# Layer 0 in 21 full chunks instead of 24, gated before the down product, and the last rounds of layer 3 dealt anew

### What is the reference?

```python
probs = jax.nn.softmax(hidden_states @ router_w.T)          # 8 experts
mask = rank < sampled_k[..., None]                          # 1 to 6 experts a token
scores = jnp.where(mask, probs, 0.0)
for e in range(E):                                          # E, I = 8, 336
    g = jnp.einsum('bsh,ih->bsi', hidden_states, gate_w[e])
    u = jnp.einsum('bsh,ih->bsi', hidden_states, up_w[e])
    y = jnp.einsum('bsi,hi->bsh', silu(g) * u, down_w[e])
    out = out + scores[..., e:e + 1] * y
```

### What was edited?

The 2,688 inner units of layer 0 stand in 21 chunks of 128. A chunk takes 16 units of each of the eight experts, so that row p of a chunk belongs to expert p // 16 and the gates of a group, transposed once, hold for every chunk. The up weights are read where they lay, with a step of 21 elements between columns; the down weights are loaded in 21 transfers instead of one. VectorE multiplies the u product by the transposed gates (ScalarE's copy goes), one Y gathers all chunks of a group, and VectorE adds it to x once. A group's layer 0 work starts four steps earlier, over two trips. The tiles of round 9's segment are dealt over seven slots instead of five and those of the last over three instead of four; the last gathers of groups 4 to 6 move by a slot and each waits for one tile's result.

```diff
-TRIP = CHUNKS[0]
+TRIP = CHUNKS[0] * ROWS[0] // P
+LEAD = 4
...
-        9: (132, 137), 10: (137, 141)}
+        9: (132, 139), 10: (139, 142)}
+DEALT = {0: [1] * 20 + [4, 5, 5, 4, 4], 1: [2, 2, 3, 1, 3, 3, 2, 2, 2] + [1] * 22, 9: [2, 2, 2, 2, 3, 3, 4]}
+DEALT_FROM = {0: OVER - 1, 1: -9, 9: 132}
...
-GATHERS |= {S: [(1, g, s, range(T)) for g in groups for s in range(2)] for S, groups in ((135, [4, 5]), (139, [6]), (143, [7]))}
+GATHERS |= {136: [(1, g, s, range(T), FIRST[9] + 5 + 2 * T * (g - 4) + T * s) for g in (4, 5) for s in range(2)],
+            140: [(1, 6, s, range(T), FIRST[10] + 6 + T * s) for s in range(2)],
+            143: [(1, 7, s, range(T), None) for s in range(2)]}
...
+        wg_by, wu_by = (w[:, :, :].rearrange("p c r -> p (c r)").rearrange("p (r c) -> p c r", c=TRIP) for w in (wg, wu))
...
+        gateT = [ytmp[:, k, :, :].rearrange("p t d -> p (t d)") for k in range(2)]
+        gates = x2T[:, 2, :]
...
-                group0 = trip + 1 if trip + 1 < GROUPS else None
+                layer0 = [(trip + 1, s + LEAD), (trip + 2, s + LEAD - TRIP)]
...
-            sp.dma_start(wd[0:ROWS[0], :, :], d["wd0"]).then_inc(rest_loaded, 16)
+            for j in range(SHARE):
+                c, row = divmod(j * TRIP, ROWS[0])
+                some = min(TRIP, ROWS[0] - row)
+                down = d["wd0"].rearrange("r (e c) o -> c e r o", e=EXPERTS)
+                sp.dma_start(wd[j::SHARE, 0:some, :], down[c, :, row:row + some, :]).then_inc(rest_loaded, 16)
+                if some < TRIP:
+                    sp.dma_start(wd[j::SHARE, some:TRIP, :], down[c + 1, :, 0:TRIP - some, :]).then_inc(rest_loaded, 16)
...
+            def turn_gates(g):
+                pe.wait_ge(gates_done[0].sem, gates_done[0].at(0, g, 1))
+                for t in range(T):
+                    mm = pe.transpose(B4[:, t, :], gates[:, t * P:(t + 1) * P], ident)
+                mm.then_inc(gates_psum.sem, 1)
...
-                    pe.matmul(up[b][0:ROWS[0], :], w[:, i, :], x2T[:, g % 2, :], start=True, stop=True)\
+                    pe.matmul(up[b][:, :], w[:, i, :], x2T[:, g % 2, :], start=True, stop=True)\
...
-                if c == 0:
-                    pe.wait_ge(y_read.sem, y_read.at(0, g, e))
+                if i == 0:
+                    pe.wait_ge(x_added.sem, x_added.at(0, g, 0))
                 for t in range(T):
-                    mm = pe.matmul(Y4[:, t, :], hid[0:rows, i % HRING, t * P:(t + 1) * P], wd[0:rows, i, :],
-                                   start=(c == 0 and t == 0), stop=(c == PER_UNIT[0] - 1), skip_group_check=True)
+                    mm = pe.matmul(Y4[:, t, :], hid[:, n % HRING, t * P:(t + 1) * P], wd[:, i, :],
+                                   start=(i == 0 and t == 0), stop=(i == TRIP - 1), skip_group_check=True)
...
+                if s == 24:
+                    act.wait_ge(gates_psum.sem, gates_psum.at(0, g, 1))
+                    act.activation(gateT[g % 2], B[:, :], ACT.Copy).then_inc(gateT_done.sem, 1)
...
-                act.activation(uc[0:rows, i % 2, :], up[b][0:rows, :], ACT.Copy).then_inc(up_read[b].sem, 1)
...
+                    dve.tensor_copy(gates.rearrange("p (c k) -> p c k", k=SHARE),
+                                    own[:, 544:576].unsqueeze(2).to_broadcast([P, T * EXPERTS, SHARE]))                        .then_inc(gates_done[0].sem, 1)
...
+                dve.tensor_tensor(uc[:, n % 2, :], up[b][:, :], gateT[g % 2], ALU.mult).then_inc(up_read[b].sem, 1)
...
-            def weigh_expert(g, e):
...
-                dve.tensor_tensor(ytmp[:, e % 2, :, :], Y4[:, :, :],
-                                  gates[:, g % 2, :, e].unsqueeze(2).to_broadcast([P, T, P]), ALU.mult)\
-                    .then_inc(y_read.sem, 1)
+            def add_experts(g):
+                dve.wait_ge(y_ready.sem, y_ready.at(0, g, 1))
+                dve.tensor_tensor(x[:, g, :, :], x[:, g, :, :], Y4[:, :, :], ALU.add).then_inc(x_added.sem, 1)
...
+                    if tile:
+                        pool.wait_ge(tile_y, tile + t)
                     pool.indirect_dma_start(
...
-            def add_expert(g, e):
```

More of the change, by code:

```diff
@@ L49 @@
 CHUNKS = [a * b for a, b in zip(PER_UNIT, UNITS)]
+SHARE = P // EXPERTS
+REST = 16 * (3 + SHARE + 2)
 LAG = 2
@@ L52 @@
 BANKS = 4
-TRIP = CHUNKS[0]
+TRIP = CHUNKS[0] * ROWS[0] // P
+LEAD = 4
 OVER = 4
+ENDING = 28
 GATE_SCALE = [0.5, 1.0, 0.25, 1.0]
@@ L124 @@
             for S in range(121, 121 + 2 * T)}
-GATHERS = {S: [(i, g, k // T, [k % T]) for i, g, k in some] for S, some in GATHERS.items()}
-GATHERS |= {S: [(1, g, s, range(T)) for g in groups for s in range(2)] for S, groups in ((135, [4, 5]), (139, [6]), (143, [7]))}
+GATHERS = {S: [(i, g, k // T, [k % T], None) for i, g, k in some] for S, some in GATHERS.items()}
+GATHERS |= {136: [(1, g, s, range(T), FIRST[9] + 5 + 2 * T * (g - 4) + T * s) for g in (4, 5) for s in range(2)],
+            140: [(1, 6, s, range(T), FIRST[10] + 6 + T * s) for s in range(2)],
+            143: [(1, 7, s, range(T), None) for s in range(2)]}
 ADDS = {110: [(0, 0)], 114: [(0, 1)], 118: [(1, 0)], 122: [(1, 1)], 124: [(2, 0)], 126: [(2, 1)], 128: [(3, 0)],
@@ L255, in build @@
         grec = gating("grec", 680, [P, T])
-        gates = sb("gates", [P, 2, T, EXPERTS])
         gstat = sb("gstat", [P, T, EXPERTS])
@@ L399, in build @@
         compared = two_signals("compared", 1)
-        gstep = two_signals("gstep", [12, 5, 5, 5])
+        gstep = two_signals("gstep", [13, 5, 5, 5])
         dl_done = two_signals("dl_done", 1)
@@ L408, in build @@
         act2_psum = signal("act2_psum", [1, 0, 0, 0])
[L410 to L417, removed]
+        g_ready = signal("g_ready", [TRIP])
+        u_ready = signal("u_ready", [TRIP])
+        t_ready = signal("t_ready", [TRIP])
+        up_read = [signal(f"up_read{b}", 0, 1) for b in range(BANKS)]
+        hid_ready = signal("hid_ready", [TRIP], 2)
+        gates_psum = signal("gates_psum", [1])
+        gateT_done = signal("gateT_done", [1])
+        y_ready = signal("y_ready", [1])
+        x_added = signal("x_added", [1], 1)
         mask_done = signal("mask_done", [0, 1, 1, 1])
@@ L442, in build, with up_bank @@
         table_done = signal("table_done", 1, units=len(ROUNDS), reps=1)
-        def up_bank(L, i, which=0):
-            return 2 * (i % 2) + which, i // 2
+        def up_bank(g, i, which=0):
+            n = TRIP * g + i
+            return 2 * (n % 2) + which, n // 2
         def in_trip(trip):
             turns = turns_of(0) if trip == GROUPS else []
-            for s in range(TRIP + (OVER if trip == GROUPS else 0)):
+            for s in range(-LEAD if trip < 0 else 0, ENDING if trip == GROUPS else TRIP):
                 chunk = TRIP * trip + s if 0 <= trip < GROUPS else None
-                group0 = trip + 1 if trip + 1 < GROUPS else None
+                layer0 = [(trip + 1, s + LEAD), (trip + 2, s + LEAD - TRIP)]
+                layer0 = [(g, s0) for g, s0 in layer0 if g < GROUPS and s0 >= 0]
                 group1, s1 = (trip - 1, s) if s >= OVER else (trip - 2, s + TRIP)
                 now = [turn for i, turn in enumerate(turns) if dealt(0, i) == s]
-                yield s, chunk, group0, group1 if 0 <= group1 < GROUPS else None, s1, now
+                yield s, chunk, layer0, group1 if 0 <= group1 < GROUPS else None, s1, now
         def due(trip, s):
@@ L462, in due @@
             down = n if 0 <= n < last else None
-            e = n // PER_UNIT[0] - 1
-            return down, e if n % PER_UNIT[0] == 0 and 0 <= e < last // PER_UNIT[0] and n <= last else None
+            return down, n // TRIP - 1 if n % TRIP == 0 and TRIP <= n <= last else None
         def turns_of(k):
@@ L535, in run @@
             trip(-1)
-            eng.wait_ge(rest_loaded, 4 * 16)
+            eng.wait_ge(rest_loaded, REST)
             for g in range(GROUPS + 1):
@@ L605, in trip @@
                 if g == GROUPS:
-                    sp.wait_ge(y_ready.sem, y_ready.at(0, GROUPS - 1, EXPERTS))
+                    sp.wait_ge(y_ready.sem, y_ready.at(0, GROUPS - 1, 1))
                     for done in zeroed:
@@ L738, in project0 @@
                 pe.wait_ge(xnT_done[0][LN1].sem, xnT_done[0][LN1].at(0, g, 1))
+                if g:
+                    pe.wait_ge(gateT_done.sem, gateT_done.at(0, g - 1, 1))
                 pe.matmul(B[0:HID0, :], wv0[:, :], xnT0, start=True, stop=True).then_inc(proj[0].sem, 1)
@@ L913, in layer0 @@
                     actor_logits(g)
+                if s == 24:
+                    turn_gates(g)
             def layer1(g, s):
@@ L935, in layer1, with up_product @@
                     places(1, g)
-            def up_product(g, i):
+            def up_product(n):
+                g, i = divmod(n, TRIP)
                 if i == 0:
                     pe.wait_ge(x2T_done.sem, x2T_done.at(0, g, 1))
-                for which, w, ready in ((0, wg, g_ready), (1, wu, u_ready)):
-                    b, turn = up_bank(0, i, which)
```

(149 more changed lines are left out.)

3 lines of the change are left out of this document (1 added, 2 removed).

### Where does the old version spend its time?

The page is one execution under the profiler, slowest core; times in us unless marked ns, Lnnn a source line. Parts: engine busy times, 40 slices in busy tenths (PEclk is TensorE's granted clock), DMA queues, the critical chain, the costliest instruction groups (busy, mean ns, idle before and its releaser), DMA issues.

```text
span 2132.0 us, 36107 instructions
## 1 busy us (share of the span) xinstructions
PE 1821.3 (85%) x11063; PEld 1319.1 (62%) x11063; DVE 1254.8 (59%) x3435; ACT 1054.1 (49%) x3422; POOL 893.0 (42%) x891
## 2 busy tenths in 40 slices
PE   2999989999899988888888899988799978787864
PEld 1556556565565688756556688756588855564653
DVE  2456574766756543356666667666666756765733
ACT  1444344343444422377755554555544557776621
POOL 2566767777676721313333211142221043443434
PEclk7999999999999999999998899979899979988977
DMA  4505013320520088743000548200457344342656
GB/s 148 211 4 201 15 62 112 137 98 14 131 73 4 26 296 268 241 130 110 27 19 20 195 134 307 87 27 21 154 172 263 125 127 123 116 132 76 182 163 186
DMA packets 165580, 263.29 MB, mean 123 GB/s; under 512 B 23900, under 2 KB 98718, under 8 KB 165022
## 3 DMA queue, kind: packets, MB, share of 16 engines
q1 hardware_dynamic: 143166, 231.26, 33.3%
q0 software_dynamic: 12288, 25.19, 3.9%
q10 hardware_dynamic: 9936, 4.53, 0.7%
HBM read 196.48 MB, written 82.46 MB: 131 GB/s over the span
## 4 chain that ended last, share of the span: by engine, by line
PE 54%; DVE 19%; ACT 11%; issue 7%; DMA 3%; POOL 2%; SPq 2%; ACTq 0%; DVEq 0%; POOLq 0%
PE up L943 10%; PE Y L1028 7%; PE up L1010 7%; PE Y L952 6%; ACT prob L1197 5%; PE B L836 3%; PE A L828 3%; PE up L1015 3%; PE D L846 2%; ACT probT L1203 2%; DMA wg<-list 2%; DVE nmax L1395 2%; DVE w_tile L1364 1%; ACT kbd L1185 1%; DVE tg L1618 1%
## 5 line engine op out<-in xcount | busy, mean ns | idle before, releaser
L1839 POOL DMA_INDIRECT list<-xn,pos x192 | 193.1, 1006 | 374.3 <-DVE pos L1537 201.6
L1907 POOL TENSOR_TENSOR hid<-tg,uc 112x512 f32<-112x512 f32 x192 | 250.3, 1306 | 169.0 <-ACT uc L1252 151.5
L952 PEld LDWEIGHTS Y<-wd,hid 112*128 112x128 f32 x1536 | 204.6, 196 | 143.0 <-issue 136.7
L1203 ACT ACTIVATE probT<-B 128x512 f32<-128x512 f32 x256 | 157.8, 617 | 255.7 <-PE B L836 255.3
L1618 DVE SCALAR_TENSOR_TENSOR tg<-tg,up 112x512 f32<-112x512 f32 x192 | 131.0, 683 | 217.8 <-ACT tg L1248 217.8
L952 PE MATMUL Y<-wd,hid 112*128 112x128 f32 x1536 | 210.0, 281 | 35.0 <-DVE ytmp L1628 35.0
L1248 ACT ACTIVATE tg<-up 112x512 f32<-112x512 f32 x192 | 114.6, 597 | 239.8 <-PE up L943 235.5
L1197 ACT ACTIVATE prob<-up,nmax 128x128 f32<-128x128 f32 x596 | 213.1, 392 | 3.7 <-DVE nmax L1395 3.7
L943 PE MATMUL up<-x2T,wg 128*112 128x512 f32 x384 | 206.7, 620 | 0.0
L943 PE MATMUL up<-x2T,wu 128*112 128x512 f32 x384 | 203.5, 612 | 0.0
L1729 DVE COPY xsT<-Y 128x128 f32<-128x128 f32 x255 | 73.2, 287 | 213.0 <-PE Y L980 210.6
(11 more groups left out here) (238 smaller groups left out, 3827.4 us busy)
## 6 DMA issues: line engine op xcount, KB each, us to landing
w_tile<-wt SPq DMA_DIRECT2D x43, 768.0 KB
list<-w_tile SPq DMA_DIRECT2D x21, 1536.0 KB, 13.1
w_tile<-wt SPq DMA_DIRECT2D x45, 512.0 KB
w_tile<-wt SPq DMA_DIRECT2D x55, 321.0 KB
wg<-list SPq DMA_DIRECT2D x255, 64.0 KB, 3.6
wd<-wt SPq DMA_DIRECT2D x18, 768.0 KB
list<-wu SPq DMA_DIRECT2D x186, 64.0 KB, 3.4
wd<-wt SPq DMA_DIRECT2D x16, 512.0 KB
```

What stands on the lines that cost most here:

```text
L952: mm = pe.matmul(Y4[:, t, :], hid[0:rows, i % HRING, t * P:(t + 1) * P], wd[0:rows, i, :], start=(c == 0 and t == 0), stop=(c == PER_UNIT[ ...
L1203: act.activation(probT[:, (2 * r + i) % 4, :, :], B4[:, :, :], ACT.Copy).then_inc(probT_done.sem, 1)
L1839: pool.indirect_dma_start(out=list_to(K, g)[:, :], in_=xn2[:, t, :], in_offset=None, out_offset=bass.IndirectOffsetOnAxis(ap=pos[:, g, s, ...
L1907: pool.tensor_tensor(hid[0:rows, i % HRING, :], tg[0:rows, i % 2, :], uc[0:rows, i % 2, :], ALU.mult).then_inc(hid_ready.sem, 1)
```

### What were the times without the change?

| | |
|---|---|
| median of three executions | 2132.37 us (2128.11 to 2141.53) |
| profiled execution, time | 2133.88 us |
| profiled execution, span | 2132.0 us |
| TensorE busy | 1821.3 us, 85% |
| VectorE busy | 1254.8 us, 59% |
| ScalarE busy | 1054.1 us, 49% |
| GpSimd busy | 893.0 us, 42% |
| mean granted TensorE clock | 0.923 |

### Did it help?

The kernel now needs 2.5% less time.

| | before | after |
|---|---|---|
| median of the timed executions | 2133.92 us (2128.11 to 2141.53) | 2083.23 us (2065.44 to 2088.55) |
| ratio to before | | 0.9745, 95% interval 0.9716 to 0.9774 |
| profiled execution, time and span | 2133.88, 2132.0 us | 2073.34, 2071.3 us |
| TensorE / VectorE / ScalarE / GpSimd busy | 1821 / 1255 / 1054 / 893 us | 1770 / 1291 / 931 / 781 us |
| before the first up product | 54.6 us | 64.2 us |

kbd is the tile into which ScalarE copies the attention keys, in layers 2 and 3 as well; the first and the last of these layers' copies serve as marks here.

What follows compares the result with a forecast made beforehand. TensorE was taken to set layer 0's pace, busy 83.4 of 89.5 us a trip. Saving 13.5 us a trip less 7 us for VectorE nets 6.5 us x 8 trips = 52 us; start +3, end -3: 2080 us, 2045 to 2110.

Steps and rivals of the forecast that it cites:

- A chunk costs TensorE 3.23 us, so three in each of eight trips are 78 us: Layer 0's chunk products: removing three of 24 chunks a trip saves TensorE 9.7 us a trip.
- A chunk of 128 rows costs what one of 112 does: Layer 0's chunk products: paid by columns and passes, not by rows, so fuller chunks add nothing.
- The hand-overs of Y cost 41 us in eight trips: Layer 0: eight hand-overs of Y a trip go, for which TensorE stood idle 5.1 us a trip.
- VectorE's added load gives back 7 us a trip, 56 us: Layer 0: VectorE gains 8 us a trip; 7 us a trip returns as TensorE waiting for banks.
- The start +3 us from the added transfers: Kernel start: 20 more transfers may delay the load by a few microseconds, put at +3 us.
- The end -3 us: Last round: hangs on SyncE issuing transfers for 25 us, which no slot shortens; new order given -3 us.
- It is slower if VectorE becomes the pace: Layer 0: VectorE, 66 us busy and over 24 us of waits a trip, sets the pace: 2150 us; slower 0.04.
- -52: Layer 0's trips: net gain of 6.5 us a trip over 8 trips, 52 us.

### Why the prediction came out

The main cause of the gain is the work that TensorE no longer does: three of 24 chunks a trip. With 24 chunks put back alone, all else as changed, the kernel took 2125.0 us against 2083.2 us, and 2132.7 us for the kernel before beside it. So 42 of the 51 us hang on those chunks, and 36 of the 42 stand in the stretch of the up products; all other parts together leave about 8 us. The prediction (2080 us, 2045 to 2110) had the mechanism and nearly the time, but several of its terms were mis-sized and cancelled each other. That it came within 4 us is in part luck.

- **A chunk costs TensorE 3.23 us, so three in each of eight trips are 78 us.** Mis-sized. That added up busy times of groups, and spans of successive matmuls overlap. In the chain of waits an unhindered chunk takes 2.61 us before, 63 us for the 24 removed in eight trips. The Trainium skill ("Perfetto Trace Analysis", Tensor Engine Instruction (MATMUL, LD_WEIGHTS)) says that the profiler estimates a matmul's end and does not observe it; that recorded spans add up to 3.23 us where the spacing is 2.61 us is in keeping with this.
- **A chunk of 128 rows costs what one of 112 does.** True of the down products, 0.89 us a chunk either way, and of the up products when their weights lie in consecutive columns, 1.72 us either way. But the up weights are now read with a step of 21 elements, which the prediction put at nothing: a load takes 313 instead of 178 ns, part of that shows behind the product before it, and a chunk takes 2.73 us. With the columns consecutive the load took 192 ns, the chunk 2.61 us and the kernel 2059.8 us, 23 us less by the medians and 14 us in the stretch of the up products. The Trainium skill ("SBUF — State Buffer", Door 1: The DMA port swizzle) says that accesses pay when each moves to another line of 16 bytes. It gives no price and doesn't name weight loads; a step of 84 bytes always moves to another line, and 313 against 192 ns agrees.
- **The hand-overs of Y cost 41 us in eight trips.** Too large by a third by the trace: TensorE's idle time for Y fell from 34.2 to 5.6 us, by 28.6 us. No run isolated it.
- **VectorE's added load gives back 7 us a trip, 56 us.** The size was nearly right, the path was not. With ScalarE copying the u product instead, which takes 14.4 us a trip off VectorE, the kernel took 2035.2 us, 48 us less by the medians and 39 us in the stretch. But chunk banks held TensorE up for only 2.7 us; it waited for other things that VectorE makes in the same order, normed rows (14.5 us), probabilities (7.6 us) and x (5.6 us), and its idle time fell from 30.4 to 5.0 us when VectorE was relieved. That load also ate part of the chunks' worth: with the copy, three chunks are worth 63.8 us, with VectorE's product 41.8 us (53 and 36 us in the stretch).
- **The start +3 us from the added transfers.** Too small, and the main part has another cause: it is +9.6 us. The gates must now be known before a group's first chunk, and in TensorE's order their transposes and the next group's norm stand ahead of it: 6.7 us between the last logits and the first up product, where there were none. Of the rest, 1.4 us is a longer wait for an earlier transfer (16.1 against 14.7 us for the tensor br; whether the added ones cause it isn't shown), and 1.6 us is a group of small matmuls that took 3.54 instead of 1.91 us, in one changed kernel 1.91 us as before. No engine waits for the added transfers themselves.
- **The end -3 us.** Too little: from the last key copies to the end the kernel takes 181.8 us, and 192.1 us with the old order of the last segments and gathers put back; 8 to 10 us by the traces, 6 us by medians whose intervals overlap. Most of the gain has arisen before SyncE's chain of issues, on which the prediction looked alone: the chain begins 126.0 us after the last key copy, and 135.6 us after it with the old order.
- **It is slower if VectorE becomes the pace.** It did not: VectorE was busy 449 of 643 us in that stretch, and its load cost time without setting the length of a trip.

The stretch of the up products came out at -49 us, where the forecast had -52, but the terms don't add as it added them: the chunks' 78 us stand against 42, the stepped loads' 14 to 23 us were not in it at all, and some of the 56 us for VectorE are the same microseconds that the missing chunks gave back: without the three chunks TensorE was busy 49.4 us less (661.6 to 612.2) and idle 13.0 us more (17.4 to 30.4), and all of that idle time ends with VectorE. From before to after TensorE's busy time in the stretch fell by 39.3 us (651.5 to 612.2) and its idle time by 9.6 us (40.0 to 30.4).

### What carries over to other kernels?

Take the price of a pipelined matmul from the spacing in the chain of waits, not from the busy time of its group, and look at how the weights are read as well as at how many there are: 121 ns more per load cost 14 to 23 us here, which a contiguous layout that keeps the units matched might win back; it wasn't tried. When work moves to an engine that runs in order, ask what else others wait for on that engine; the price appears there, not at the operation that was moved. Work taken from the pacing engine returns in full only as far as it doesn't wait for another engine instead: three chunks were worth 64 us beside a relieved VectorE and 42 us beside a loaded one.

### What did the runs show of the hardware?

VectorE was busy for 448.7 us in the stretch, only 30 us more than before, though its work on the chunks is some 63 us more: 168 x (0.684 + 0.675) us and about 9 us for x and the gates, against 192 x 0.682 + 64 x 0.678 us. On balance, then, its other operations became some 33 us shorter. The scaling of the actor's 50 x 512 rows takes 0.42 us before the chunks begin, 2.70 us in the trips of the kernel before and 1.47 us after (min/median/max ns, before and then after):

```profile
L1579 DVE TENSOR_SCALAR aoT<-aoT x8: 420/2696/2704, 49.5 to 652.5; 50x512 f32<-50x512 f32 x8
```

```profile
L1622 DVE TENSOR_SCALAR aoT<-aoT x8: 419/1472/1476, 52.5 to 615.0; 50x512 f32<-50x512 f32 x8
```

The timeline shows what the length follows: GpSimd's instructions beside it. In a trip before and then after (start, us):

```profile
198.03 1.26 POOL L1914 TENSOR_TENSOR x<-x,ytmp 128x512 f32<-128x512 f32 x1
198.09 2.70 DVE L1579 TENSOR_SCALAR aoT<-aoT 50x512 f32<-50x512 f32 x1 [0.25 <-POOL aoT L1882]
199.25 1.26 POOL L1907 TENSOR_TENSOR hid<-tg,uc 112x512 f32<-112x512 f32 x1
```

```profile
189.08 1.25 POOL L1951 TENSOR_TENSOR hid<-tg,uc 128x512 f32<-128x512 f32 x1
189.15 1.47 DVE L1622 TENSOR_SCALAR aoT<-aoT 50x512 f32<-50x512 f32 x1 [0.26 <-POOL aoT L1926]
```

Before, two GpSimd instructions run one behind the other, and the scaling ends 0.28 us after the second (200.79 against 200.51 us). After, GpSimd's addition to x is gone, one instruction is left, and the scaling ends 0.29 us after it (190.62 against 190.33 us). Not every operation became shorter: the addition of the attention to x in layer 1 grew from 0.68 to 1.61 us in the mean (busy us, mean ns):

```profile
L1433 DVE TENSOR_TENSOR x<-x,probT 128x512 f32<-128x512 f32 x7 | 4.8, 684 | 0.0
L1467 DVE TENSOR_TENSOR x<-x,probT 128x512 f32<-128x512 f32 x7 | 11.3, 1613 | 0.0
```

The Trainium skill ("SBUF — State Buffer", SBUF: two separate sides) says that GpSimd and some VectorE operations hold a shared port in turn, each for a whole instruction. The scaling's ends agree with that; that it was held up by two GpSimd instructions in a row is the trace's own, and no run here isolates the port. An operation of VectorE priced in one schedule is thus not its price in another.
